# Buckets of edges padded to pairs of tiles, one PSUM accumulation per pair, bf16 operands for queries, keys and one-hots

### What is the reference?

```python
def gnn(x, edge_index, edge_attr):                 # N = 3125 nodes, 50000 edges, 16 heads
    qkv = x @ Wqkv + bqkv                          # 128 query, 128 key, 256 value columns
    ...
    s, t = (edge_index[0], edge_index[1])          # source and target of each edge
    qe = q[s] * SCALE + (edge_attr @ Wq_rpe + bq_rpe).reshape(e, H, D)
    ke = k[t] + (edge_attr @ Wk_rpe + bk_rpe).reshape(e, H, D)
    compat = jnp.einsum('ehd,ehd->eh', qe, ke)
    attn = _segment_softmax(compat, s, n)          # over the edges of one source node
    msg = (v[t] * attn[..., None]).reshape(e, DIM)
    return jax.ops.segment_sum(msg, s, num_segments=n)

x = x + gnn(_layernorm(x), jnp.stack([src, dst]), edge_attr_18)
x = x + ffn(_layernorm(x)[None])[0]                # router, the best half less one, gelu MLP
```

### What does the change do?

- A bucket is filled up to a whole number of pairs of tiles. The loop over tiles is fixed at 448 tiles (28 chunks), where it was 416 (26).
- The two tiles of a pair have one bucket: the sums of both are accumulated in one PSUM tile (two products, one start), and added to `acc` once. Four PSUM tiles are used by two batches in turn.
- The attributes are split into their bf16 parts in `place_edges`, where the record is built (ScalarE copies and rounds, VectorE subtracts), and are stored in the record, which grows from 22 to 60 words. The split on ScalarE and GpSimd in `attend` is gone.
- The queries of the nodes are split into three bf16 parts; the product with the one-hot is three bf16 products instead of one in float32. The one-hots are transposed as bf16 (the upper halves of their words).
- The key rows of a batch are added by one float32 product with 512 columns, instead of four with 128.

The diff, with unchanged lines left out:

```diff
-NSC = (EP * EC + NB * (TILE - 1)) // TILE // SC
+PAIR = 2 * TILE
+NSC = -(-((EP * EC + NB * (PAIR - 1)) // PAIR * 2) // SC)
...
-ONE, SRC, LOW, DST, WIDE = ATTRS, ATTRS + 1, ATTRS + 2, ATTRS + 3, ATTRS + 4
+ATTR_PARTS, WEIGHT_PARTS = (0, 0, 0, 1, 1, 2), (0, 1, 2, 0, 1, 0)
+PAIRS = len(ATTR_PARTS)
+AK = ATTRS + 1
+KS = PAIRS * AK
+SRC, LOW, DST, WIDE = KS // 2, KS // 2 + 1, KS // 2 + 2, KS // 2 + 3
 ...
-assert GROUPS == 2 * NB - 1 and TALLIES % 2 == 0 and (EP * EC + NB * (TILE - 1)) // TILE <= NT
+assert GROUPS == 2 * NB - 1 and TALLIES % 2 == 0 and (EP * EC + NB * (PAIR - 1)) // PAIR * 2 <= NT
...
-            "q": lasting("q_sb", [BN, NB, QK]),
+            "q": lasting("q_sb", [BN, NB, 3, QK], BF16),
...
         record = sb("record", [EP, 2, HALF, WIDE])
+        record_parts = record[:].rearrange("p u k w -> p (u k w)").bitcast(BF16).rearrange("p (u k w) -> p u k w", u=2, k=HALF)[:, :, :, 0:KS].rearrange("p u k (j a) -> p u k j a", a=AK)
+        attr_rest = sb("attr_rest_of_group", [EP, 2, HALF, ATTRS])
+        q_whole = sb("q_whole", [BN, QK])
+        q_rest = sb("q_rest", [BN, QK])
...
         def _(pool):
-            nc.gpsimd.memset(record[:, :, :, ONE], 1.0).then_inc(ones_set, 1)
+            nc.gpsimd.memset(record_parts[:, :, :, 0:3, ATTRS].rearrange("p u k j -> p (u k) j"), 1.0).then_inc(ones_set, 1)
+            nc.gpsimd.memset(record_parts[:, :, :, 3:6, ATTRS].rearrange("p u k j -> p (u k) j"), 0.0).then_inc(ones_set, 1)
...
                 act.wait_ge(records_free, n + 1)
-                act.activation(record[:, u, :, 0:ATTRS], attr_sb[:, bass.ds(n * (HALF * ATTRS), HALF * ATTRS)].rearrange("p (k a) -> p k a", a=ATTRS), ACT.Copy)
+                group = attr_sb[:, bass.ds(n * (HALF * ATTRS), HALF * ATTRS)].rearrange("p (k a) -> p k a", a=ATTRS)
+                act.activation(record_parts[:, u, :, 0:3, 0:ATTRS], group.unsqueeze(2).broadcast_to([EP, HALF, 3, ATTRS]), ACT.Copy).then_inc(part_made, 1)
 ...
-                act.activation(record[:, u, :, DST].bitcast(I32), dst_i[:, columns(n)], ACT.Copy).then_inc(records_built, 1)
+                act.activation(record[:, u, :, DST].bitcast(I32), dst_i[:, columns(n)], ACT.Copy)
+                act.wait_ge(rest_made, n * 2 + 1)
+                act.activation(record_parts[:, u, :, 3:5, 0:ATTRS], attr_rest[:, 0].unsqueeze(2).broadcast_to([EP, HALF, 2, ATTRS]), ACT.Copy).then_inc(part_made, 1)
 ...
+                act.wait_ge(rest_made, n * 2 + 2)
+                act.activation(record_parts[:, u, :, 5, 0:ATTRS], attr_rest[:, 1], ACT.Copy).then_inc(records_built, 1)
...
                 dve.wait_ge(qkv_ready, i + 1)
-                nc.vector.scalar_tensor_tensor(c["q"][:, bass.ds(i, 1), :].rearrange("p a d -> p (a d)"), W0[0:BN, 0:QK], -SCALE,
-                                               bq_scaled[:], ALU.mult, ALU.add)
+                q = c["q"][:, bass.ds(i, 1)].rearrange("p a j d -> p (a j) d")
+                nc.vector.scalar_tensor_tensor(q_whole[:], W0[0:BN, 0:QK], -SCALE, bq_scaled[:], ALU.mult, ALU.add).then_inc(q_split, 1)
 ...
+                dve.wait_ge(q_split, i * 5 + 1)
+                nc.vector.tensor_copy(q[:, 0], q_whole[:]).then_inc(q_split, 1)
+                dve.wait_ge(q_split, i * 5 + 2)
+                nc.vector.tensor_tensor(q_rest[:], q_whole[:], q[:, 0], ALU.subtract).then_inc(q_split, 1)
+                dve.wait_ge(q_split, i * 5 + 3)
+                nc.vector.tensor_copy(q[:, 1], q_rest[:]).then_inc(q_split, 1)
+                dve.wait_ge(q_split, i * 5 + 4)
+                nc.vector.tensor_tensor(q[:, 2], q_rest[:], q[:, 1], ALU.subtract).then_inc(q_split, 1)
...
                     one_hots(n + 1, 1 - u)
+                dve.wait_ge(part_made, n * 2 + 1)
+                dve.wait_ge(records_built, n) if not isinstance(n, int) or n > 0 else None
+                nc.vector.tensor_tensor(attr_rest[:, 0], attr_sb[:, bass.ds(n * (HALF * ATTRS), HALF * ATTRS)].rearrange("p (k a) -> p k a", a=ATTRS),
+                                        record_parts[:, u, :, 0, 0:ATTRS], ALU.subtract).then_inc(rest_made, 1)
...
                 last.then_inc(ranks_ready, 1)
+                dve.wait_ge(part_made, n * 2 + 2)
+                dve.wait_ge(rest_made, n * 2 + 1)
+                nc.vector.tensor_tensor(attr_rest[:, 1], attr_rest[:, 0], record_parts[:, u, :, 3, 0:ATTRS], ALU.subtract).then_inc(rest_made, 1)
...
         distance = sb("distance", [128, BATCH, BN])
-        ATTR_PARTS, WEIGHT_PARTS = (0, 0, 0, 1, 1, 2), (0, 1, 2, 0, 1, 0)
-        PAIRS = len(ATTR_PARTS)
-        KS = PAIRS * K
 ...
-        parts = sb("attr_parts", [128, RING, SC, PAIRS, K], BF16)
-        arest = sb("attr_rest", [128, 2, SC, K])
+        parts = rec[:].rearrange("p u t w -> p (u t w)").bitcast(BF16).rearrange("p (u t w) -> p u t w", u=RING, t=SC)[:, :, :, 0:KS]
 ...
-        node_rows = sb("node_rows", [BN, 2, BATCH * 128])
+        node_rows = sb("node_rows", [BN, 2, BATCH * 128], BF16)
...
                 pool.sem_inc(indices_seen, 1)
-                pool.wait_ge(part_ready, n * 3 + 1)
-                nc.gpsimd.tensor_tensor(arest[:, 0], rec[:, u, :, 0:K], parts[:, u, :, 0, :], ALU.subtract).then_inc(rest_ready, 1)
-                pool.wait_ge(part_ready, n * 3 + 2)
-                pool.wait_ge(rest_ready, n * 2 + 1)
-                nc.gpsimd.tensor_tensor(arest[:, 1], arest[:, 0], parts[:, u, :, 3, :], ALU.subtract).then_inc(rest_ready, 1)
...
             nc.scalar.activation(ident_b[:], ident[:], ACT.Copy).then_inc(ident_ready, 1)
-            def attr_part(g, rg, pg, part):
-
-                first, count = ATTR_PARTS.index(part), ATTR_PARTS.count(part)
-                if part == 0:
-                    act.wait_ge(records_in[pg], rg * 16 + 16)
-                    source = rec[:, pg, :, 0:K]
-                else:
-                    act.wait_ge(rest_ready, g * 2 + part)
-                    source = arest[:, part - 1]
-                nc.scalar.activation(parts[:, pg, :, first:first + count, :], source.unsqueeze(2).broadcast_to([128, SC, count, K]), ACT.Copy).then_inc(part_ready, 1)
-
-            for part in range(3):
-                attr_part(0, 0, 0, part)
-
...
                     nc.scalar.activation(onehot[:, pg, bb * BATCH:(bb + 1) * BATCH], distance[:], ACT.Relu, scale=-1.0, bias=ones[:, 0:1]).then_inc(onehot_ready, 1)
-                if b == 1 and exists(n + 1, NSC):
-                    attr_part(n + 1, cyc + (p + 1) // RING, (p + 1) % RING, 0)
...
                         act.wait_ge(rescaled, g + 1)
-                        nc.scalar.activation(first_node[:, pg:pg + 1], P_rows[0:BN, 0:1], ACT.Copy)
-                    nc.scalar.activation(node_rows[:, bb % 2], P_rows[0:BN, :], ACT.Copy).then_inc(node_rows_ready, 1)
-                if b == 1 and exists(n + 1, NSC):
-                    attr_part(n + 1, cyc + (p + 1) // RING, (p + 1) % RING, 1)
+                        nc.scalar.activation(first_node[:, pg:pg + 1], P_nodes[:, 0:1], ACT.Copy)
+                    nc.scalar.activation(node_rows[:, bb % 2], P_nodes[:], ACT.Copy).then_inc(node_rows_ready, 1)
...
                     if exists(Z):
-                        a = acc[:, bass.ds(regs[k], 1), :].rearrange("p a d -> p (a d)")
-                        dve.wait_ge(added, Z * BATCH + (k + BATCH))
-                        dve.wait_ge(sums_ready, Z * BATCH + (RING * SC + k + 1))
-                        nc.vector.tensor_tensor(a, a, P_z[k][0:BN, 0:ACCW], ALU.add).then_inc(added, 1)
+                        a = acc[:, bass.ds(regs[2 * k], 1), :].rearrange("p a d -> p (a d)")
+                        dve.wait_ge(added, Z * BATCH + (2 * k + 2 * BATCH))
+                        dve.wait_ge(sums_ready, Z * BATCH + (RING * SC + 2 * k + 2))
+                        nc.vector.tensor_tensor(a, a, P_z[2 * (bz % 2) + k][0:BN, 0:ACCW], ALU.add).then_inc(added, 2)
...
                     full_maxima(m)
-                add_sums(1)
 ...
-                add_sums(2)
 ...
-                add_sums(3)
...
                     part_values(m)
+                add_sums(1)
...
                         for k in tiles:
-                            pe.wait_ge(added, Z * BATCH + (k + 1))
-                            nc.tensor.matmul(P_z[k][0:BN, 0:ACCW], onehot[:, pz, bz * BATCH + k], weighted[:, bz % 2, k].rearrange("p h d -> p (h d)"),
-                                             start=True, stop=True).then_inc(sums_ready, 1)
+                            pe.wait_ge(added, Z * BATCH + (2 * k + 2))
+                            for t in range(2):
+                                last = nc.tensor.matmul(P_z[2 * (bz % 2) + k][0:BN, 0:ACCW], onehot[:, pz, bz * BATCH + 2 * k + t],
+                                                        weighted[:, bz % 2, 2 * k + t].rearrange("p h d -> p (h d)"), start=t == 0, stop=t == 1)
+                            last.then_inc(sums_ready, 2)
...
                 if exists(A):
-                    pe.wait_ge(part_ready, ga * 3 + 3)
```

(42 more changed lines are left out.)

### Where does the old version spend its time?

One profiled execution on the slowest core, in us unless ns is written; L12 is line 12 of the kernel. 1 busy time (PEld: TensorE's weight loads), 2 busy tenths in 40 slices (PEclk: granted clock), 3 DMA queues, 4 the chain that ended last, 5 costly groups with the idle time before them and its releaser, 6 DMA issues. The chain is left out here.

```text
span 1513.9 us, 30829 instructions
## 1 busy us (share of the span) xinstructions
PE 1258.6 (83%) x8255; PEld 1041.8 (69%) x8256; DVE 1071.0 (71%) x2890; ACT 643.1 (42%) x1632; POOL 866.1 (57%) x883
## 2 busy tenths in 40 slices
PE   5777787888787870799898989898989997489998
PEld 4665675776665650688787878787878785267776
DVE  8664555555555452468888888888888888797993
ACT  0111111111111111777776767677777773233332
POOL 0177777777777775667777767677767771000000
PEclk9966556555666555989999999999999999699999
DMA  9100000000000002445454545454545452401002
GB/s 310 27 19 19 19 14 19 19 19 19 19 14 19 19 20 61 131 115 141 126 137 127 141 120 141 118 137 125 143 119 141 126 128 35 147 0 44 0 0 85
DMA packets 112812, 119.76 MB, mean 79 GB/s; under 512 B 69270, under 2 KB 89830, under 8 KB 112486
## 3 DMA queue, kind: packets, MB, share of 16 engines
q0 software_dynamic: 39168, 86.26, 21.8%
q1 hardware_dynamic: 69838, 28.71, 7.9%
q10 hardware_dynamic: 3736, 4.06, 0.8%
HBM read 101.68 MB, written 17.23 MB: 79 GB/s over the span
## 5 line engine op out<-in xcount | busy, mean ns | idle before, releaser
L765 POOL DMA_INDIRECT kv<-kv_rows,rec x416 | 435.5, 1047 | 125.4 <-issue 121.9
L387 POOL DMA_INDIRECT edge_records<-record,slot x392 | 386.7, 986 | 136.9 <-issue 123.4
L995 DVE TENSOR_TENSOR acc<-acc,ps_z 128x272 f32 x416 | 179.3, 431 | 73.8 <-issue 28.7
L1062 PE MATMUL ps_z<-weighted,onehot 128*128 128x272 f32 x832 | 225.3, 405 | 4.7 <-DVE acc L995 4.7
L537 PEld LDWEIGHTS ps_a<-running,low_rows 128*128 128x128 f32 x784 | 154.8, 297 | 36.9 <-issue 36.6
L1062 PEld LDWEIGHTS ps_z<-weighted,onehot 128*128 128x128 f32 x832 | 145.0, 192 | 43.3 <-DVE acc L995 18.9
L409 ACT ACTIVATE record<-attr_sb 128x144 f32 (+1 forms) x49 | 15.8, 323 | 360.0 <-SPq L369 360.0
L537 PE MATMUL ps_a<-running,low_rows 128*128 128x25 f32 x784 | 152.2, 354 | 10.2 <-issue 9.1
L1138 PE MATMUL ps_q<-q_sb,node_rows 128*128 x832 | 154.2, 306 | 0.0
L1104 PE MATMUL ps_k<-kv,ident 128*128 128x128 f32 x832 | 152.9, 305 | 0.0
L1138 PEld LDWEIGHTS ps_q<-q_sb,node_rows 128*128 128x128 f32 x832 | 128.0, 194 | 12.3
(11 more groups left out here) (217 smaller groups left out, 2382.6 us busy)
## 6 DMA issues: line engine op xcount, KB each, us to landing
kv<-kv_rows,rec POOLq DMA_INDIRECT x416, 3.1
edge_records<-record,slot POOLq DMA_INDIRECT x392, 2.1
kv_rows<-kv_out SPq DMA_DIRECT2D x25, 192.0 KB, 1.9
edge_records<-empty SPq DMA_DIRECT2D x16, 286.0 KB, 10.9
rec<-edge_records SPq DMA_DIRECT2D x26, 176.0 KB, 3.8
x_sb<-in_x_dram ACTq DMA_DIRECT2D x1, 3072.0 KB
attr_sb<-in_edge_attr_dram SPq DMA_DIRECT2D x1, 2646.0 KB
x_again<-in_x_dram SPq DMA_DIRECT2D x4, 640.0 KB, 4.4
```

Of the source, the lines that this page charges most:

```text
L387: nc.gpsimd.indirect_dma_start(out=records, out_offset=bass.IndirectOffsetOnAxis(ap=slot[:, u, k:k + 1], axis=0), in_=record[:, u, k, :], ...
L765: nc.gpsimd.indirect_dma_start(out=kv[:, u, t, :], out_offset=None, in_=kv_rows, in_offset=bass.IndirectOffsetOnAxis(ap=rec[:, u, t, DST:D ...
L995: nc.vector.tensor_tensor(a, a, P_z[k][0:BN, 0:ACCW], ALU.add).then_inc(added, 1)
L1062: nc.tensor.matmul(P_z[k][0:BN, 0:ACCW], onehot[:, pz, bz * BATCH + k], weighted[:, bz % 2, k].rearrange("p h d -> p (h d)"), start=True, ...
```

### How fast was the old version?

| what | before |
|---|---|
| median of three runs | 1518.69 us |
| the profiled execution: time, span | 1515.62 us, 1513.9 us |
| mean granted TensorE clock | 0.835 |
| busy: PE, VectorE, ScalarE, GpSimd | 1258.6, 1071.0, 643.1, 866.1 us |
| scatters of records in place_edges | 392, mean 986 ns |
| gathers of key and value rows in attend | 416, mean 1047 ns |
| sums added to acc by VectorE (128x272) | 416, mean 431 ns |
| copy of a group's attributes into its records (128x144) | 49, mean 323 ns |
| prefill of the record array | 16 transfers of 286 KB |
| one chunk's records read | 26 transfers of 176 KB |
| DMA in the first fortieth of the span (37.8 us) | 310 GB/s |

### Did it help?

Faster: a run takes 1.3% less time than it did.

The changed kernel takes 1498.51 us, the median of four runs (1497.37 to 1499.71), beside 1517.86 us for the kernel before on the same chip: ratio 0.987, 95% interval 0.985 to 0.989, 19 us less. The profiled execution has a span of 1497.9 us at a mean granted clock of 0.831.

A forecast was written before the change was run, and what follows sets the result against it. TensorE was taken to set the pace of the attention loop, GpSimd that of sorting. From 1518.7 us, 27 less in attention and 10 more in sorting gave 1502 us; likeliest 1500 us, range 1468 to 1535.

The forecast's parts named there:

- VectorE's halved adds do not matter, because VectorE does not set the pace: Attention loop: VectorE loses two adds of 0.43 us a batch, but does not set the pace, so no gain was counted.
- The attribute split left engines that do not matter: Attention loop: ScalarE loses the attribute copies without setting the pace; GpSimd needs 5.4 us a batch for gathers, just behind TensorE.
- TensorE's products give 0.8 us a batch, 90 us in all: Attention loop: cheaper query and key products and node transposes save TensorE 0.8 us a batch, giving 5.6 us, taken as 5.7.
- Two more chunks cost 51 us: Attention loop: 28 chunks instead of 26, so 112 batches instead of 104, add 51 us at the old pace.
- The prefill is hidden: Start of the kernel: the prefill, three times as large, goes on beside the counting and should cost no time.
- Sorting loses 10 us: Sorting stage: attribute parts passed between VectorE and ScalarE and the query splits nearly use up GpSimd's slack; 10 us added.
- the way that was feared: Sorting stage: VectorE's ranking waits for a record's release, 1.5 us in each of 49 groups, 74 us, ending near 1565 us.

### Why the time came out as forecast, and the reasons did not

The forecast was 1500 us and the kernel took 1498.5. Of the six steps behind it three were wrong and a fourth was more than twice too large. That the total came out is luck: the forecast had the attention stage 27 us shorter and the start unchanged; measured were 44 us shorter and a start 19 us longer, and the two misses cancel. Sorting, forecast to lose 10 us, lost 9.5.

The main cause of the gain is that TensorE, VectorE and GpSimd were all near their limit in the attention loop, and the change took work from each of them at once. The loop went from 6.34 us a batch to 5.56, and its stage from 717.9 to 673.7 us although it has 8% more tiles.

- *VectorE's halved adds do not matter, because VectorE does not set the pace*: wrong, the costliest miss of a reason. With one sum and one add per tile put back, the changed kernel takes 1572.0 us; its attention stage is 749 us instead of 674. Then VectorE waits 3.7 us for queries where it otherwise waits 42.6, and GpSimd idles 60 us. Before the change VectorE looked idle for a sixth of the loop, but half of that, 53 of 100 us, stood before its adds and was no wait for another engine: 25.1 us for one another and 27.7 us for nothing that the profile shows. What makes up the 75 us is not fully taken apart. On TensorE, which is still busy 94% of that loop, a batch is 0.62 us longer, 0.35 of them in the query products: a tile's come every 0.353 us, where they come every 0.257 us in the changed kernel. Another 0.22 us are in the sums and the waits behind them. Two PSUM tiles instead of four cost only 9 us. Two adds per batch that nobody waits for cost 30 us, but they also lengthened GpSimd's gathers from 1.073 to 1.131 us, 26 us over the loop, so they do not tell what VectorE's time alone is worth.
- *The attribute split left engines that do not matter*: wrong. The forecast counted only gathers for GpSimd, 5.4 us a batch. With the split in the loop and the pairs in place, a chunk of GpSimd takes 24.7 us, 6.2 us a batch, of which two subtractions and a wait for ScalarE are 2.5 us. Taken apart by two kernels with equal products on TensorE, which differ beside the split only in the size of the records in that stage, the split's leaving is worth 47 us: 760.2 against 713.1 us in the stage, each from one execution. Over the whole kernel the medians differ by 15 us, 1555.4 against 1540.0, because the second one also has the longer start and sorting. The split also slowed VectorE in places: the subtraction that makes `shifted` took 1.05 us while GpSimd subtracted beside it, and 0.425 us on average in the changed kernel. The Trainium skill, "SBUF — State Buffer", section "Who interferes with whom", says that a VectorE instruction with two SBUF inputs contends with a GpSimd instruction that reads SBUF. The trace agrees: both inputs of `shifted` are in SBUF, and so are those of the GpSimd subtraction that started 0.04 us before it.
- *TensorE's products give 0.8 us a batch, 90 us in all*: right in direction, too large. Putting all products back costs 39 us in the stage (713.1 against 673.7), the queries and one-hots 19, the keys alone 14. By the starts of TensorE's instructions a batch saves 0.19 us in the queries (forecast 0.35), 0.18 in the keys (0.25) and 0.17 in the transposes of the one-hots (0.2), 0.54 us and not 0.8; and 0.17 us of that comes back in the sums and the waits behind them. With products as before TensorE is busy 98% of the loop, so it sets the pace there at 5.90 us; taking its work away soon meets GpSimd, whose gathers and the gaps between them fill 552 of 561 us in the changed kernel.
- *Two more chunks cost 51 us*: nearly right. With only the padding the kernel took 1571.5 us, 53 us more by the ratio; its profiled execution, 4.6 us above the median, shows 59.5 us in the attention stage.
- *The prefill is hidden*: wrong, 19 us. VectorE had ended counting at 55.1 us and stood 18.2 us. The kernel before with its prefill tripled starts its first scatter 20 us later and takes 1.35% longer, also 20 us. The forecast had no row for this: a timeline of the first 100 us shows that counting ends at 54.8 us, and the profile's slices that the DMA engines were already busy for nearly all of the first 38 us.
- *Sorting loses 10 us*: 9.5 measured, but not in the way that was feared. GpSimd waits less for slots than before (5.5 us in all, 13.2 before). Each scatter takes 25 ns longer. Most of it lies in the scatters that begin while VectorE makes its 1.2 us one-hot comparison: 46 of them averaged 1.20 us before, 37 averaged 1.43 us after, all others 0.96 us before and 0.97 after.

So, in the profiled executions, +19 (start), +10 (sorting), +60 (tiles), and in the attention stage -17 for the accumulation alone, -47 for the split on top of it, -39 for the products on top of both: -104 against +88, 16 us less in all. The order matters: the accumulation is worth 17 us alone and 75 us when it comes last. That fits several engines near their limit, where relieving one alone soon meets the next.

The query products of two tiles in the changed kernel, by timeline of TensorE (start us, us, instruction), in a batch where the sums had run without a wait:

```profile
831.33 0.22 PE L1140 MATMUL ps_q<-wstack,attr_rows 114*128 114x128 bf16 x1
831.39 0.33 PE L1142 MATMUL ps_q<-q_sb,node_rows 128*128 x3
831.56 0.22 PE L1140 MATMUL ps_q<-wstack,attr_rows 114*128 114x128 bf16 x1
831.62 0.33 PE L1142 MATMUL ps_q<-q_sb,node_rows 128*128 x3
```

And with one sum and add per tile, in a batch where TensorE had just waited for VectorE:

```profile
835.42 0.22 PE L1140 MATMUL ps_q<-wstack,attr_rows 114*128 114x128 bf16 x1
835.48 0.47 PE L1142 MATMUL ps_q<-q_sb,node_rows 128*128 x3
835.79 0.22 PE L1140 MATMUL ps_q<-wstack,attr_rows 114*128 114x128 bf16 x1
835.85 0.51 PE L1142 MATMUL ps_q<-q_sb,node_rows 128*128 x3
```

The four bf16 products of a tile take 0.23 us in the first and 0.37 us in the second, when the old pair of products took 0.35 us on average. With an add per tile 75 of 101 batches were slow (0.40 us a tile on average, against 0.23), and their sums had taken 2.49 us before them, against 1.89 us before the others. So a late VectorE seems to cost TensorE twice, the wait and slower products behind it; no run changed this alone.

### What carries over to other kernels?

In a pipeline where several engines are occupied for over nine tenths of a step, count for each engine its whole order of work in a step, with the gaps between its own instructions and all its small ones; the share of busy time can hide an engine that sets the pace. A gain on one engine then shows only if the others lose work too, and undoing one part of a change measures another number than doing it alone. Before a transfer is called hidden, look up in the timeline when the first instruction that needs it runs. And work added to an engine to measure what its time is worth must read from where the old work read, or it may slow another engine.

### What did the runs show of the hardware?

- An indirect DMA that GpSimd begins while VectorE runs an instruction with two inputs in SBUF is held until after that instruction; one that is already under way is not. In the changed kernel the 78 gathers that began during the product `weighted` averaged 1.51 us, and nearly all ended 0.82 us after it. The 101 that were under way when it began averaged 0.96 us, all others 0.98 us. The 30 that began during the product of queries and keys, which has one input in PSUM, and met no `weighted` took 0.945 us. The timeline shows it singly:

```profile
826.15 1.21 DVE L1030 TENSOR_TENSOR weighted<-kv,weights 128x1024 f32<-128x1024 f32 x1
826.73 1.44 POOL L788 DMA_INDIRECT kv<-kv_rows,rec  x1 [0.30 <-issue]
828.48 0.95 POOL L788 DMA_INDIRECT kv<-kv_rows,rec  x1 [0.30 <-issue]
829.39 1.22 DVE L1030 TENSOR_TENSOR weighted<-kv,weights 128x1024 f32<-128x1024 f32 x1
829.73 1.70 POOL L788 DMA_INDIRECT kv<-kv_rows,rec  x1 [0.30 <-issue]
```

  Both long gathers end 0.8 us after VectorE's product does, whenever they began. The Trainium skill, "SBUF — State Buffer", section "Who interferes with whom", tells of a probe in which a `tensor_tensor` did not stall DMA, and infers as the reason that a `tensor_tensor` takes only the read interface of the shared ports, and descriptor generation needs the write interface. The rows above differ, and the measurement decides.
- So less work on VectorE can go with a slower GpSimd, by the moment at which the two meet. With the queries back in float32 and their split gone, the scatters that began during the one-hot comparison averaged 1.68 us (47 of them; 46 at 1.62 us with all products as before), where 37 averaged 1.43 us in the changed kernel. Sorting lasted 535 and 531 us in these two profiled executions, beside 518 to 521 us in the five kernels with the split. That the moment makes the difference was not tried.
- A stream of bf16 products of 128 columns, addressed by registers, ran at 0.06 us per product in some batches and at 0.09 us in others, with the granted clock at 0.99 in both loops. The slow batches stood mostly where the sums before them had taken longer. What makes it was not tried.
